# Separating the batch rows of attention scores: an added penalty and a maximum in place of a mask product and a sum

**Profiler page.** The page is one execution under the profiler, slowest core; times in us unless marked ns, Lnnn a source line. Parts: engine busy times, 40 slices in busy tenths (PEclk is TensorE's granted clock), DMA queues, the critical chain, the costliest instruction groups (busy, mean ns, idle before and its releaser), DMA issues.

```text
span 3307.3 us, 33237 instructions
## 1 busy us (share of the span) xinstructions
PE 2967.4 (90%) x11760; PEld 2216.1 (67%) x11760; DVE 1811.8 (55%) x2527; ACT 1199.5 (36%) x1805; POOL 92.6 (3%) x65
## 2 busy tenths in 40 slices
PE   8999999999999999996988899888878887897765
PEld 6878878888888887785777777777544444444432
DVE  4456443555345544441456676556776577557653
ACT  4334333443234423432544444444223213322321
POOL 0000000000000000002100000000000000000000
PEclk9999999999999999998999999999989998998887
DMA  4222245423442344588221222221664555455420
GB/s 153 101 76 101 96 149 163 140 89 122 142 131 94 109 138 141 185 294 316 83 85 62 83 83 96 102 89 63 261 235 178 195 206 197 181 200 197 188 98 35
DMA packets 159024, 467.84 MB, mean 141 GB/s; under 512 B 11216, under 2 KB 76880, under 8 KB 116944
## 3 DMA queue, kind: packets, MB, share of 16 engines
q1 hardware_dynamic: 89168, 430.84, 36.3%
q10 hardware_dynamic: 68736, 35.66, 3.6%
q0 software_dynamic: 1024, 0.07, 0.0%
HBM read 380.54 MB, written 85.99 MB: 141 GB/s over the span
## 4 chain that ended last, share of the span: by engine, by line
PE 26%; DVE 17%; ACT 7%; issue 2%; DMA 2%; DVEq 0%; SPq 0%; ACTq 0%
PE bank L1481 14%; DVE work L1158 4%; PE bank L1431 3%; PE bank L1444 3%; DVE work L1162 2%; PE bank L1415 2%; PE bank L1503 2%; DVE work L1105 1%; DVE o_sb L1166 1%; DVE ws L1215 1%; DVE w_att L1139 1%; ACT k_st L888 1%; PE bank L1456 1%; DVE sc L1111 1%; DMA ring_f<-wf 1%
## 5 line engine op out<-in xcount | busy, mean ns | idle before, releaser
L502 DVE TENSOR_TENSOR w_lo<-w_raw,w_hi 128x512 fp32r<-128x512 f32 x544 | 371.8, 691 | 749.5 <-ACT w_hi L365 748.5
L365 ACT CAST w_hi<-w_raw 128x512 fp32r<-128x512 f32 x544 | 331.3, 616 | 411.4 <-PE bank L644 228.1
L644 PE MATMUL bank<-x_hi,w_hi 128*128 128x512 f32 x1024 | 402.2, 393 | 15.4 <-DVE w_lo L502 15.4
L644 PE MATMUL bank<-h_hi,w_hi 128*128 128x512 f32 x1024 | 402.3, 393 | 5.2 <-ACT stage L440 3.7
L644 PE MATMUL bank<-x_lo,w_hi 128*128 128x512 f32 x1024 | 400.2, 391 | 0.0
L644 PE MATMUL bank<-x_hi,w_lo 128*128 128x512 f32 x1024 | 400.1, 391 | 0.0
L644 PE MATMUL bank<-h_hi,w_lo 128*128 128x512 f32 x1024 | 399.0, 390 | 0.0
L644 PE MATMUL bank<-h_lo,w_hi 128*128 128x512 f32 x1024 | 399.0, 390 | 0.0
L1415 PE MATMUL bank<-s_in,w_qk 128*128 128x512 f32 x1536 | 380.8, 404 | 11.6 <-POOL ident L851 11.6
L1415 PEld LDWEIGHTS bank<-s_in,w_qk 128*128 128x128 f32 x1536 | 295.2, 194 | 73.4 <-POOL ident L851 12.0
L644 PEld LDWEIGHTS bank<-x_hi,w_hi 128*128 128x128 f32 x1024 | 193.5, 189 | 57.3 <-issue 11.4
(11 more groups left out here) (163 smaller groups left out, 3572.9 us busy)
## 6 DMA issues: line engine op xcount, KB each, us to landing
ring_f<-wf SPq DMA_DIRECT2D x96, 1024.0 KB, 6.9
w_raw<-w1r SPq DMA_DIRECT2D x32, 1024.0 KB, 4.9
w_raw<-w1i SPq DMA_DIRECT2D x32, 1024.0 KB, 4.9
w_raw<-w2r SPq DMA_DIRECT2D x32, 1024.0 KB, 5.5
s<-stage ACTq DMA_DIRECT2D x128, 256.0 KB, 4.9
w_raw<-w2i SPq DMA_DIRECT2D x32, 1024.0 KB, 5.8
s_in<-s SPq DMA_DIRECT2D x32, 1024.0 KB, 6.6
o<-o_stage SPq DMA_DIRECT2D x64, 512.0 KB, 2.7
```

Of the source, the lines that this page charges most:

```text
L365: act.copy(w_hi[:, q, :], w_raw[:, slot, q * QC:(q + 1) * QC]).then_inc(wh_ready, 1)
L502: dve.tensor_tensor(w_lo[:, q, :], w_raw[:, slot, q * QC:(q + 1) * QC], w_hi[:, q, :], ALU.subtract).then_inc(wl_ready, 1)
L644: mm = pe.matmul(out, a_, b_, start=(kt == 0 and k == 0), stop=(kt == KT - 1 and k == 2))
```

**Old kernel.**

- time, median of 3 runs (range): 3309.71 us (3309.17 to 3310.62)
- profiled execution, its time and its span: 3309.21 us, 3307.3 us
- busy over the span: PE, PEld, DVE, ACT, POOL: 90%, 67%, 55%, 36%, 3%
- busy in 1995 to 2100 us (about one attention tile), of 105 us: PE, DVE, ACT: 93.44, 62.88, 47.08 us
- start of the fourth score group in two successive tiles: 2014.73 and 2113.70 us
- PE idle before its first score product (1572.96 us): 16.14 us

**Reference program.**

```python
qr, qi = heads(sr @ Wq_r.T + bq_r), heads(si @ Wq_i.T + bq_i)     # keys and values alike
ar = einsum('bhnd,bhmd->bhnm', qr, kr) + einsum('bhnd,bhmd->bhnm', qi, ki)
ai = einsum('bhnd,bhmd->bhnm', qi, kr) - einsum('bhnd,bhmd->bhnm', qr, ki)
w  = softmax(sqrt(ar ** 2 + ai ** 2 + 1e-08) * HD ** -0.5)         # over m, 4 values
out_r, out_i = einsum('bhnm,bhmd->bhnd', w, vr), einsum('bhnm,bhmd->bhnd', w, vi)
```

**Change tried.** Before, `extract` multiplied each score bank by a mask (1 where the column's batch row is the partition's own, 0 elsewhere) into a buffer and summed over the 32 columns of each group. After, each score bank gets a third product ahead of the two score products and accumulated with them: `rows_of` (32 x 128, bf16, 1 where the partition belongs to the batch row) times `others` (32 x 32, bf16, 0 on the diagonal, -3e38 elsewhere, repeated 16 times). This leaves own scores as they are and puts the others far below, and VectorE takes one maximum over each 32 columns straight from PSUM. The bank is released by that maximum rather than by the mask product. GpSimd makes the two constants; TensorE waits for them at the start of the stage.

```diff
-        mask=sb("mask", [P, 32]),
+        rows_of=sb("rows_of", [32, P], BF16),
+        others=sb("others", [32, 32], BF16),
...
@@ gpsimd
+            pool.memset(rows_of[:, :], 0.0).then_inc(S["consts2"], 1)
+            pool.memset(others[:, :], -3e38).then_inc(S["consts2"], 1)
+            pool.wait_ge(S["consts2"], 4)
+            pool.affine_select(out=rows_of[:, :].rearrange("p (n b) -> p n b", n=N),
+                               in_=rows_of[:, :].rearrange("p (n b) -> p n b", n=N), compare_op=ALU.not_equal,
+                               fill=1.0, base=0, pattern=[[0, N], [-1, 32]], channel_multiplier=1)\
+                .then_inc(S["mask_made_a"], 1)
+            pool.affine_select(out=others[:, :], in_=others[:, :], compare_op=ALU.not_equal, fill=0.0, base=0,
+                               pattern=[[-1, 32]], channel_multiplier=1).then_inc(S["mask_made_a"], 1)
...
@@ vector, extract
-                for pair in range(2):
-                    made = []
-                    for g in (2 * pair, 2 * pair + 1):
-                        f = SCORES * t + 4 * ft + g
-                        c.wait(c.k - 1 + g % 2)
-                        dve.wait_ge(S["score_done"], f + 1)
-                        tmp = work[:, (g % 2) * 512:(g % 2 + 1) * 512].rearrange("p (x b) -> p x b", b=32)
-                        ins = dve.tensor_tensor(tmp, score_bank(f)[:, :].rearrange("p (x b) -> p x b", b=32),
-                                                mask[:, :].unsqueeze(1).broadcast_to([P, 16, 32]), ALU.mult)
-                        ins.then_inc(S["score_free"], 1)
-                        made.append((f, g, tmp))
-                    for f, g, tmp in made:
-                        dve.wait_ge(S["score_free"], f + 1)
-                        c.step(dve.tensor_reduce(sc[:, ft, g].rearrange("p h k m -> p (h k m)"), tmp, AX.X, ALU.add))
+                for g in range(N):
+                    f = SCORES * t + 4 * ft + g
+                    dve.wait_ge(S["score_done"], f + 1)
+                    dve.tensor_reduce(sc[:, ft, g].rearrange("p h k m -> p (h k m)"),
+                                      score_bank(f)[:, :].rearrange("p (x b) -> p x b", b=32), AX.X, ALU.max)\
+                       .then_inc(S["score_free"], 1)
...
@@ vector, softmax
                 c.wait(c.k)
+                dve.wait_ge(S["score_free"], SCORES * t + SCORES)
...
@@ vector, start of the stage
-            dve.wait_ge(S["ident_made"], 1)
-            a = c.step(dve.tensor_reduce(mask[:, :], ident[:, :].rearrange("p (n b) -> p b n", b=32), AX.X, ALU.add))
-            c.wait(a)
...
@@ tensor, scores
                     out = score_bank(f)[:, :].rearrange("p (h k c) -> p h k c", h=2, k=2)
+                    pe.matmul(score_bank(f)[:, :].rearrange("p (x b) -> p x b", b=32), rows_of[:, :],
+                              others[:, :].unsqueeze(1).broadcast_to([32, 16, 32]), start=True, stop=False)
                     for h in range(2):
                         mm = pe.matmul(out[:, h], q_st[:, h, g * P:(g + 1) * P], k_st[:, h, :, g * P:(g + 1) * P],
-                                       start=True, stop=True)
+                                       start=False, stop=h == 1)
                     mm.then_inc(S["score_done"], 1)
...
             pe.wait_ge(S["ident_made"], 1)
+            pe.wait_ge(S["mask_made_a"], 2)
```

More of the change, by code:

```diff
@@ L695, in mix @@
         w_qk, w_v, v_sb, q_st, k_st = (att[k] for k in ("w_qk", "w_v", "v", "q_st", "k_st"))
-        sc, w_att, mx, mask, s_in = (att[k] for k in ("sc", "w_att", "mx", "mask", "s"))
+        sc, w_att, mx, rows_of, others, s_in = (att[k] for k in ("sc", "w_att", "mx", "rows_of", "others", "s"))
         work, o_sb, stage = (att[k] for k in ("work", "o", "stage"))
```

**Outcome.** Run time went up by 0.79%.

The changed kernel takes 3335.5 us (median of 4 runs, 3331.42 to 3337.94) against 3309.44 us before (4 runs): ratio 1.0079, 95% interval 1.0061 to 1.0096. It is 0.8% slower.

The account below looks back on a forecast made before the run. A loop through VectorE and TensorE was taken to set each attention tile, with only TensorE's part changeable: -2.0 us per tile, -14 in seven tiles, +4 in the first, about -10 in total; predicted 3300 us, 3292 to 3310.

Parts of the forecast that it names:

- The price of the added product: TensorE's score groups: one added 512-column product per bank at 0.22 us, about 0.9 us per group of four.
- The second score group: Attention stage, group two of a tile: throttled to 5.71 us by VectorE, would go at 4.4 to 4.5, -1.2.
- The first tile: First attention tile: no transposes and no throttled group, pays for added products in all four groups, +4 us.
- The gain in the waits for VectorE: Two transposes per tile, waiting 2.00 us for VectorE's correction behind an extraction, start earlier: -1.3 us twice.
- The maximum read from PSUM: VectorE's extraction: if it costs like the sum, half goes away, 0.68 of 1.36 us per bank.
- What is on the path and what is not: TensorE's score groups: three and four pay for added products, +1.8 us per tile; group one pays in slack.
- The delayed constants: Start of the stage: new GpSimd constants delay a start behind which TensorE idles 16 us anyway, 0.
- The way to the other side: Small product costs 0.5 us; groups three and four lose 4 us per tile; about 3321 us; slower by over 0.2%: 0.13.

**Why the prediction was wrong.**

The prediction was 3300 us, faster; measured was 3335.5 us, slower.

**The price of the added product was taken from the wrong neighbours. This step failed, and it is the main cause of the result.** The prediction took 0.22 us for a 512-column product of 32 rows, from products of 128 rows around it: 0.25 us for a 512-column one of the projections and 0.22 for a record of the score group, which has only 256 columns. Between 128-row products the one of 32 rows cost 0.49 us, because TensorE no longer loaded the next weights while a product ran: the weight loads stood idle 0.23 us behind the small product and 0.33 us ahead of it. With the small product added and VectorE's old mask product and sum kept, the kernel took 3367.6 us, 57 more than before. With the constants padded with rows to 128, and nothing else changed, a product cost 0.22 us and the kernel took 3304.3 us, 31 us less than the changed one and within the predicted 3292 to 3310. With 32 rows in a 4-byte type like that of the products around it took 3352.6 us, so the change of type is not the reason. With the four small products of a group in a row it took 3316.6 us: the price belongs to the border between the two kinds.

The Trainium skill, page "TensorE: Matmul & The Clock Gate", says under "Why this matters for your kernels" that a single product over 32 rows takes the same time as one over 128. That agrees for the product itself: its record lasts 0.39 us with 32 rows and with 128, and four such products in a row took 0.96 us with a border behind them. What one costs between 128-row products is more, 0.49 against 0.22 us. The same page, Part 3 under "The mechanism", says that weight loads overlap running products only when their row groups differ; the same section also lets a load go ahead when it goes to the background weight buffer. With the constants padded to 128 rows, the loads of 128-row products ran beside 128-row products (four loads, 0.85 us together, started with the small product ahead of them), which share all their rows, so for this kernel the first of the two does not hold as it stands and the measurement decides. The loads around a 32-row product stood idle for 0.23 and 0.33 us.

**The second score group was misread.** In each tile TensorE makes four groups of score products, one per quarter of the features. The 5.71 us of the second before were put down to VectorE, which frees the group's banks, and the faster release was to shorten it. TensorE was at 0.50 of its full clock there, after idling 4.85 us. With the maximum and without the small product VectorE had freed all four banks 1.6 us after the group's start, and the group still took 6.6 us, at a granted clock of 0.51. The faster release could not shorten it, and the change put four more products into it, which cost more at half the clock: where the clock was 0.50 throughout, a bank of the changed kernel took 2.54 us, against 1.38 at full clock. In the changed kernel the stretch from second group to third took between 21.13 us (granted clock 1.00) and 25.83 us (0.80). Over seven tiles it took 167.6 us against 168.0 before, where the prediction had 17.5 us of gain. Two large terms cancel in it: the second group itself took 18.3 us more (forecast: 8.4 less), and the rest of the stretch 18.7 less (forecast: 9.1 less), since one wait a tile was 1.3 us shorter there (9 us of it) and a later drop of the clock, which before had followed the 2.00 us wait, no longer came. That drop was in no term of the prediction, so part of the gain there is luck. The first tile went wrong in the same way: its first group, behind 16 us of idle time, ran at a granted clock of 0.50 (0.63 before) and took 9.67 us instead of 5.26, and the tile's three stretches took 9.4 us more, where about 3 had been counted.

**The gain in the waits for VectorE was right.** Removing half of the extraction was to free two transposes per tile 1.3 us earlier. The waits of 2.00 us fell to 0.69 and 0.64. With the maximum and without the small product the kernel took 3286.0 us, 24 us less than before: 9.6 us from the third group to the fourth, 1.37 a tile, and 15.2 us from second to third, where behind the shorter wait the clock stayed at 1.00. The maximum read from PSUM cost 0.685 us, like the sum (0.675).

**What is on the path and what is not was right.** The prediction had the first group of a tile in TensorE's slack and the later ones paid in full. With products added, the time from the first group to the second did not grow (138.7 us over seven tiles against 139.2), and the fourth group paid in full, 13.7 us over seven tiles. The delayed constants cost nothing, as forecast: the first score product started at 1572.26 us, against 1572.96 before.

**The sum.** In the attention stage: fourth groups +13.7, first groups -0.5, second to third -0.4, third to fourth +4.8 (about seven times the four products' 1.96 less the shorter wait's 1.3), first tile +9.4, last group +1.9, together +28.9 us. The prediction had about -10. The way to the other side that it named, a small product at 0.5 us, is the one that happened, but not for the reason it gave: the change of type cost nothing, the 32 rows did. Its 3321 us were too low. By its own terms (4 us lost and 2.6 gained per tile, 8 us for the sixteen products of the first tile) the sum is about 3328 us, and it counted no loss in the second group and none by the clock in the first tile.

**What to carry to other kernels.**

Take the price of an added product from a product of the same row count between the same neighbours; if none is in the trace, a product on fewer rows than its neighbours is the risk. Filling it with zero rows to 128 brought it from 0.49 to 0.22 us for 512 columns and saved 31 us here; where that isn't possible, put such products side by side, which saved 19 us. And before an engine is charged with another's slow group, read the granted clock of that group: a product group behind an idle time may be slow by itself.

**What the runs showed of the hardware that was not expected.**

- A 32-row product of 512 columns cost 0.49 us between 128-row products, 0.22 us when filled to 128 rows, and 1.05 us for four in a row with their borders.
- In fp32r on 32 rows its weight load of 0.18 us was not hidden either: a bank took 1.49 us, against 1.38 with the bf16 load of 0.09 us.
- The mean granted clock says little about the cost of the drops. Over the whole span it was 0.954 before and 0.955 after, yet within the changed kernel the same stretch took 21.13 or 25.83 us by whether and for how long the clock dropped in it. Why it fell in some tiles and not in others after the same 2.9 us of idle time was not settled.
